# Three edits together: order of GpSimd's last scatters, one block for both expert stages, and the products beside the last eight delta rows

## The diff under test

Retention's last units put each scatter between GpSimd's masks and roots instead of behind them, and one placement moves ahead of a residual. The two expert stages become one block with shared buffers: no barrier and no clearing of semaphores between them; the second stage's first gather waits for the scatters and for `tabled`, and the store of `fa` is waited for at the end. In the last eight delta rows the Wfc products are cut in two halves each and spread over five waves; the Wproj product, the reciprocal and the keeping of group g move from the end of row g's step into the next row's, ahead of its gate product, with another PSUM tile as target for six of the seven groups; and `prepare` moves from ahead of the first wave to behind the last one.

```diff
@@ retention, GpSimd
-                    if u < GROUPS:
-                        mask(u, 0)
-                    if 0 <= r < GROUPS:
-                        gate_root(r)
...
+                    if u >= GROUPS - 1:
+                        for b in range(GB):
+                            if u < GROUPS:
+                                mask(u, b)
+                            if b == 0 and u < GROUPS:
+                                gate_root(r)
+                            if b == 1 and u < GROUPS:
+                                norm_root(n)
+                            scatter(nc, pool, g, dram, q, b)
+                            if b == 0 and u == GROUPS:
+                                gate_root(r)
+                            if b == 1 and u == GROUPS:
+                                norm_root(n)
+                            if b == 1 and u == GROUPS + 1:
+                                gate_root(r)
+                        continue
@@ retention, VectorE
+                    if u == GROUPS:
+                        gate_place(nc, dve, ch, g, c, u - 3, seen[:, 64:64 + 2 * GB * NE])
                     if normed:
                         residual(n)
...
-                    if 0 <= u - 3 <= GROUPS - 3:
+                    if 0 <= u - 3 < GROUPS - 3:
@@ experts: field_basis and combine_first
         sp.dma_start(dram["fa"], e[:]).then_inc(stored, 16)
+
+    def sync_end(sp):
         sp.wait_ge(stored, 16)
...
-        all_scattered(pool, g)
...
         field_sync(sp)
-        sp.wait_ge(loaded_2, 16 * NE)
+        sp.wait_ge(tabled, 1)
+        all_scattered(sp, g)
...
         field_tensor(pe)
+        pe.wait_ge(g["placed"], GROUPS)
+        pe.wait_ge(exps, 1)
...
         tile_tables(nc, ch, g, w, c)
+        dve.sem_inc(tabled, 1)
         field_vector(dve)
+        dve.wait_ge(loaded_2, 16 * NE)
@@ one block
             @block.sync
             def _(sp):
-                tile_sync(sp)
-                mix_sync(sp)
+                sync_1(sp)
+                mix_sync_1(sp)
+                sync_2(sp)
+                mix_sync_2(sp)
+                field_stored(sp)
...
@@ delta rule, PE
-    FILL, FED = [0, 2, 4, 10, 14, 16], [0, 2, 3, 4]
+    FILL, FED = [0, 2, 4, 10, 14, 16], [0, 1, 2, 5, 7, 8]
...
+        def result(g):
+            return w_ps[:].rearrange("p h t -> p (h t)") if g < RING - 2 else fc_ps[HT - 1]
...
+                def feed(r, g, halves):
+                    for half in halves:
+                        j, cols = half // 2, slice(half % 2 * GT // 2, (half % 2 + 1) * GT // 2)
...
+                        last = nc.tensor.matmul(fc_ps[j][:, cols], w["Wfc"][:, j * D:(j + 1) * D], slot(g)[0][:, cols], start=True, stop=True)
...
                     for i in range(2):
                         project_v(r, i)
+                    if g is not None and g > 0:
+                        project_back(g - 1)
...
-                        if g is not None and wave in FED:
-                            feed(r, g, FED.index(wave))
+                        if g is not None and wave < len(FED) - 1:
+                            feed(r, g, range(FED[wave], FED[wave + 1]))
...
                     output(before, range(2, H))
-                    if g is not None:
+                    if g == RING - 2:
                         project_back(g)
@@ delta rule, VectorE
+                    if g is not None and g > 0:
+                        inverse_mean_square(g - 1)
                     scale_v(r)
...
-                    if g is not None:
-                        prepare(g)
+                    if g is not None and g > 0:
+                        keep_group(g - 1)
...
                     for wave in range(WAVES):
                         solve(r, wave)
...
+                    if g is not None:
+                        prepare(g)
...
-                    if g is not None:
-                        inverse_mean_square(g)
...
-                    if g is not None:
+                    if g == RING - 2:
+                        inverse_mean_square(g)
                         keep_group(g)
```

More of the change, by code:

```diff
@@ L456, in _ @@
                     n, r, q = u - 1, u - 2, u - 4
-                    if u < GROUPS:
-                        mask(u, 0)
-                    if 0 <= r < GROUPS:
+                    if u >= GROUPS - 1:
[14 more added lines that the diff above has]
+                        continue
+                    mask(u, 0)
+                    if 0 <= r:
                         gate_root(r)
-                    if u < GROUPS:
-                        mask(u, 1)
-                    if 0 <= n < GROUPS:
+                    mask(u, 1)
+                    if 0 <= n:
                         norm_root(n)
@@ L467, in _ @@
                     for b in range(GB):
-                        if 0 <= q < GROUPS:
+                        if 0 <= q:
                             scatter(nc, pool, g, dram, q, b)
-                        if u < GROUPS and b in (0, 2):
+                        if b in (0, 2):
                             mask(u, 2 + b // 2)
@@ L846, in tiles_first @@
     xT = m.sb("xT", [128, 2, SLOTS])
-    h1 = m.sb("h1", [128, 2, HT, SLOTS])
-    h2 = m.sb("h2", [128, 2, HT, SLOTS])
+    hid = m.sb("hid", [128, 2, 2 * HT, SLOTS])
+    h1, h2 = hid[:, :, 0:HT, :], hid[:, :, HT:, :]
     y = m.sb("y", [128, YS, 2, D])
@@ L1180, in vector, with tiles_second @@
         tile_tables(nc, ch, g, w, c)
+        dve.sem_inc(tabled, 1)
         field_vector(dve)
[L1183 to L1194, removed]
-                tile_sync(sp)
-                mix_sync(sp)
[L1198 to L1219, removed]
-    HT, XR, WR, AR, YS = 4, 4, 4, 6, 3
[L1221 to L1232, removed]
+        dve.wait_ge(loaded_2, 16 * NE)
+    return (yt, g["pairs"][:].rearrange("p a b c r -> p (a b c r)")), field_sync_end, sync, tensor, scalar, vector, gpsimd
+def tiles_second(nc, m, w, c, dram, kept):
+    HT, XR, WR, AR, YS = 4, 4, 4, 6, 3
+    xg, aim, mine, one, total, wt, xT, y = (kept[name] for name in ("xg", "aim", "mine", "one", "total", "wt", "xT", "y"))
+    xT_ps, h_ps, y_ps = kept["xT_ps"], kept["h_ps"], kept["y_ps"]
+    h = kept["hid"]
     gathered = [m.sem(f"gathered{i}") for i in range(XR)]
@@ L1336, in tiles_second, with combine_second @@
     return ([h_ps[0][:].rearrange("p a b -> p (a b)"), h_ps[1][:].rearrange("p a b -> p (a b)")], stored, YS), sync, tensor, scalar, vector, gpsimd
-def combine_second(nc, m, w, c, dram, turn_ps, stored, YS):
+def combine_second(nc, m, w, c, dram, yt, spare, turn_ps, stored, YS):
     YR = 3
[L1341 to L1344, removed]
+    rows = spare[:, 0:2 * GT].rearrange("p (n b d) -> p n b d", n=2, b=GB)
+    x2T = spare[:, 2 * GT:4 * GT].rearrange("p (n t) -> p n t", n=2)
+    none = spare[:, 4 * GT:5 * GT]
     loaded = [m.sem(f"loaded{i}") for i in range(YR)]
@@ L1404, in _ @@
             def _(sp):
-                tile_sync(sp)
-                mix_sync(sp)
+                sync_1(sp)
[3 more added lines that the diff above has]
+                field_stored(sp)
             @block.tensor
             def _(pe):
-                tile_tensor(pe)
-                mix_tensor(pe)
+                tensor_1(pe)
+                mix_tensor_1(pe)
+                tensor_2(pe)
+                mix_tensor_2(pe)
             @block.scalar
             def _(act):
-                tile_scalar(act)
+                scalar_1(act)
+                mix_scalar_1(act)
+                scalar_2(act)
             @block.vector
             def _(dve):
-                tile_vector(dve)
-                mix_vector(dve)
+                vector_1(dve)
+                mix_vector_1(dve)
+                vector_2(dve)
+                mix_vector_2(dve)
             @block.gpsimd
             def _(pool):
-                tile_gpsimd(pool)
+                gpsimd_1(pool)
+                mix_gpsimd_1(pool)
+                gpsimd_2(pool)
 def field_attention(nc, w, c, dram):
@@ L2367, in attend, with turn_output @@
                     last.then_inc(s["o_made"], 1)
-                def turn_output(r, i):
+                def turn_output(r, i, g=None):
                     pe.wait_ge(s["o_done"], r.n * 2 + i + 3)
+                    if i == 0 and g is not None and g > 0:
+                        pe.wait_ge(s["y_kept"], g)
                     if i == 1:
@@ L2384, in output @@
                         last.then_inc(s["wo_made"], 1)
[L2386 to L2393, removed]
+                def feed(r, g, halves):
+                    for half in halves:
+                        j, cols = half // 2, slice(half % 2 * GT // 2, (half % 2 + 1) * GT // 2)
+                        if half == 0:
+                            pe.wait_ge(late_in, LATE)
+                            pe.wait_ge(s["mlp_in"], g * 32 + 32)
+                        if half % 4 == 0:
+                            pe.wait_ge(s["ad_kept"], r.n * 2 + j // 2 + 1)
```

(21 more changed lines are left out.)

34 lines of the change are left out of this document (15 added, 19 removed).

## The program it belongs to

```python
# layer 0
x = x + retention(cond(x))                     # 16 heads of 8
x = x + ffn(cond2(x))                          # two mixtures of 8 experts, the best 2 for each token:
    # cond2: relu(x W1) -> relu(. W2) -> W3;  ffn: gelu(x W1) W2, routed again on cond2's output
# layer 1
a = field_attention(x)                         # uses fa = softmax(fp @ pe), fp from the condition
for each of the 32 batches:                    # "rows": gated delta rule, 8 heads, 128 steps,
    S = alpha*S; S += k (v - k S) beta; o = q S   # here as triangular solves over blocks of 32
    o = rms_norm(o) * w * silu(gate); h = o @ Wo
x3 = x + h;  y = relu(rms_norm(x3) @ Wfc)**2 @ Wproj;  x3 = x3 + y
x = x3 + last_ffn(rotate(x3))                  # rotation by quaternions, quantised weights
```

## Where the time went without the edit

| | |
|---|---|
| time, median of 3 runs | 1981.84 us (1981.5 to 1981.86) |
| the profiled execution's own time | 1993.04 us |
| its span in the trace | 1990.9 us |
| granted TensorE clock, mean | 0.904 |
| busy: PE, PE weight load | 82%, 58% of the span |
| busy: DVE (VectorE), ACT (ScalarE), POOL (GpSimd) | 63%, 54%, 44% |

### Profiler output for the unedited kernel

The page is one execution under the profiler, slowest core; times in us unless marked ns, Lnnn a source line. Parts: engine busy times, 40 slices in busy tenths (PEclk is TensorE's granted clock), DMA queues, the critical chain, the costliest instruction groups (busy, mean ns, idle before and its releaser), DMA issues. The chain is left out here.

```text
span 1990.9 us, 43080 instructions
## 1 busy us (share of the span) xinstructions
PE 1642.5 (82%) x15379; PEld 1160.8 (58%) x15379; DVE 1258.4 (63%) x3287; ACT 1067.8 (54%) x3158; POOL 875.8 (44%) x1094
## 2 busy tenths in 40 slices
PE   0899719993359966999976899999999999899887
PEld 0354408982249953666645777777777776445533
DVE  7587634544344556887855767777777776466566
ACT  0353304441124424988943467777777777666543
POOL 0235654665546631443430876706244260622243
PEclk9997759995569976999988999999999999999988
DMA  2930014323112242000002322231222223120001
GB/s 66 397 108 23 26 42 120 107 71 118 39 53 71 74 137 99 33 21 26 24 28 77 83 63 64 58 77 39 75 51 72 60 54 82 44 51 30 16 12 42
DMA packets 157896, 136.14 MB, mean 68 GB/s; under 512 B 90005, under 2 KB 130262, under 8 KB 155542
## 3 DMA queue, kind: packets, MB, share of 16 engines
q1 hardware_dynamic: 148630, 115.09, 19.6%
q0 software_dynamic: 9088, 18.70, 2.9%
HBM read 77.17 MB, written 56.54 MB: 67 GB/s over the span
## 5 line engine op out<-in xcount | busy, mean ns | idle before, releaser
L829 POOL DMA_INDIRECT y<-moe_y,moe_aim x156 | 177.4, 1137 | 149.4 <-DVE moe_y L1322 62.7
L2725 DVE TENSOR_TENSOR delta_sv<-delta_sv,delta_zp 32x256 f32<-32x256 f32 x384 | 161.3, 420 | 118.6 <-PE delta_zp L2358 111.0
L1782 ACT ACTIVATE field_p<-field_sp,field_nm 128x128 f32<-128x128 f32 x512 | 180.3, 411 | 0.8 <-DVE field_nm L1866 0.7
L2642 POOL TENSOR_TENSOR delta_dd<-delta_dd,delta_prod 128x30 f32<-128x30 f32 (+11 forms) x270 | 154.8, 573 | 21.2
L2640 POOL TENSOR_TENSOR delta_prod<-delta_ll,delta_dd 128x30 f32<-128x30 f32 (+11 forms) x270 | 150.5, 557 | 21.2
L2635 POOL TENSOR_TENSOR delta_dd<-delta_ll,delta_minus 128x1024 f32<-128x1024 f32 (+1 forms) x9 | 24.2, 2687 | 298.4 <-DMA delta_ll<-lanes 298.4
L2358 PE MATMUL delta_zp<-delta_sv,delta_ct 128*32 128x128 f32 x1536 | 121.6, 279 | 11.3 <-DVE delta_sv L2725 10.9
L1782 ACT ACTIVATION_READ_ACCUMULATOR field_p<-field_sp,field_nm 128x1 f32 x512 | 128.4, 251 | 0.0
L2709 DVE SCALAR_TENSOR_TENSOR delta_la<-delta_xp,delta_ck,delta_dc 128x256 f32<-128x256 f32 x256 | 107.6, 476 | 5.9 <-PE delta_xp L2316 4.2
L2358 PEld LDWEIGHTS delta_zp<-delta_sv,delta_ct 128*32 128x32 f32 x1536 | 69.8, 109 | 70.3 <-DVE delta_sv L2725 35.8
L1294 ACT ACTIVATE moe_h<-moe_hp,moe_wt 128x256 f32<-128x256 f32 x156 | 64.1, 471 | 83.7 <-PE moe_hp L1267 83.7
(11 more groups left out here) (567 smaller groups left out, 4476.9 us busy)
## 6 DMA issues: line engine op xcount, KB each, us to landing
delta_al<-alpha SPq DMA_DIRECT2D x33, 512.0 KB
pairs<-c_none SPq DMA_DIRECT2D x16, 1032.0 KB, 16.4
moe_xg<-pairs SPq DMA_DIRECT2D x78, 129.0 KB
moe_yt<-y SPq DMA_DIRECT2D x16, 512.0 KB, 4.7
w_E<-in_E_dram SPq DMA_DIRECT2D x1, 4624.0 KB, 36.3
w_E<-in_E_dram SPq DMA_DIRECT2D x8, 578.0 KB
lanes<-delta_la SPq DMA_DIRECT2D x256, 16.0 KB, 1.5
delta_di<-inverses SPq DMA_DIRECT2D x64, 64.0 KB, 2.3
```

The source lines that it names most:

```text
L829: nc.gpsimd.indirect_dma_start(results, bass.IndirectOffsetOnAxis(ap=aim[:, t % AR, j:j + 1], axis=0), y[:, t % YS, j, :], None).then_inc( ...
L1782: last = nc.scalar.activation(p[:, slot, h, :], s_ps[i][:, k, :], ACT.Exp, bias=nm[:, slot, h:h + 1], accum_out=zs[:, slot, h:h + 1])
L2642: last = nc.gpsimd.tensor_tensor(dd[lanes, a + 1:, 0:a], dd[lanes, a + 1:, 0:a], pr, ALU.subtract)
L2725: nc.vector.tensor_tensor(sv[rows, two, :], sv[rows, two, :], z_ps[2 * pair // HH][rows, at, :], ALU.subtract).then_inc(s["z_kept"], 1)
```

## Expected

The prediction took the three edits' stages to follow each other, so their shares add: expert stages 6.5, retention's tail 2, late delta rows 14, sum 22.5 us; 21 taken for collisions gives 1961 us, range 1952 to 1973.

## On the chip

The edit saved 1.7% of the run time.

The changed kernel takes 1948.81 us (median of 4 runs, 1942.69 to 1949.56) against 1981.85 us of the kernel before (4 runs): ratio 0.9828, 95% interval 0.9810 to 0.9846. All ratios in this document leave out three executions at a much lower granted clock: one of the kernel before (2159.82 us) and one each of two kernels with parts of the change (2850.21 and 1993.9 us).

The account below looks back on a forecast made before the run.

Parts of the forecast that it names:

- this sum for the late rows: Last eight delta rows: 1.5 us in each of six rows, preparations 3, first row's wait 2; together 14 us.
- The expert stages in one block: Between the two expert stages: second stage's first gather can start near 565.5 instead of 571.97 us, 6.5 us saved.
- The 2.4 us taken for the landing: Expert stages: estimated landing of the first routing's last scatter, about 2.4 us, which remains before the second stage's first gather.
- Retention's tail: End of retention on GpSimd: new order fills idle gaps of 2.21 and 1.95 us ahead of two roots; 2 us gain.
- The forecast delay of the roots: Retention's tail on GpSimd: roots and masks wait for up to two scatters, which delays the last group.
- The late rows' turn: Late delta rows: moved product and reciprocal let ct start about 3 us earlier; about 1.5 us stay in six rows.
- The halves of the feeds change little: Late delta rows: cutting the Wfc products fed between waves into halves changes little; no us given.
- The preparations: Late delta rows: preparations, such as the 1.77 us product of weights, no longer hold up first waves; 3 us over all rows.
- the wait on GpSimd's addition: First late delta row: its wait on GpSimd's addition, some 2 us, is hidden by the change.
- The other side: Late rows: product and reciprocal delay the gate product fully in seven rows, 25 us lost, 1998 us; chance of slower 0.03.
- the 2.5 us of the prediction: Late delta rows: idle time of only some 2.5 us ahead of the gate product and scale_v, where moved work now stands.

## Review

### Why the forecast had the way and the order right and the size too small

The change made the kernel 33 us faster (1981.85 to 1948.81 us), and 21 us were forecast, with 1952 us as the lower bound. The main cause of the gain is the last eight delta rows: with that edit alone the kernel took 1954.65 us against 1980.17, ratio 0.9881 (0.9858 to 0.9904), that is 23.6 us. The prediction gave it 14. The step that failed is this sum for the late rows. It put the halves of the Wfc products at nothing, and they are worth 4.6 us alone (1.8 to 7.3) and 5.6 in place (23.6 with them, 18.0 without; 5.1 by the traces). The other 4 us were not timed apart; the traces show them in the turn between rows (1.8 us a row and not 1.5), in the first two rows (some 9 us together, where the sum had 5 and the preparations' share) and in the last row, which the sum left out.

**The expert stages in one block: right.** The prediction said that of the time between the last scatter and the first gather of the second stage only the scatter's landing remains, 6.5 us saved. The gap fell from 8.9 to 2.2 us, and the edit alone measured 7.9 us (5.1 to 10.5). The 2.4 us taken for the landing came without a row; the changed kernel's trace has 2.3.

**Retention's tail: the small size was right, the number isn't settled.** 2 us were forecast. By the means of the traces the edit brings the next stage forward by 3.4 us; timed alone it gave 0.8 us (-2.2 to 3.6). The forecast delay of the roots is there too, 1.3 to 1.8 us each.

**The late rows' turn: mechanism right, size too small.** (ct is VectorE's first product of a new row, the waves are the six steps of its solve, the outputs follow them.) The step was: ct can start 3 us earlier, and half of it goes again because the Wproj product and the reciprocal now stand ahead of the gate product, so that 1.5 us stay in each of six rows. In a steady row (the third with a group beside it) the traces show:

| from .. to | before | late rows edited | |
|---|---|---|---|
| ct .. first wave | 6.51 us | 7.87 us | +1.4 |
| first .. last wave's end | 9.77 us | 8.96 us | -0.8 |
| last wave .. outputs | 4.62 us | 2.76 us | -1.9 |
| outputs .. next ct | 3.97 us | 2.61 us | -1.4 |
| the row | 24.87 us | 22.21 us | -2.7 |

The turn gave 3.2 us, as said, and 1.4 went again, so 1.8 us stayed where 1.5 were forecast. What failed is the account of the rest: the 1.5 us per row left out the wave trains (0.8 us more in each row), and it was multiplied by six where the last row gives more, too: its outputs start 19.4 us after its ct and not 22.1. How much of that 2.7 us reaches the end varies: from that ct to the end the traces have 131.2 to 132.5 us with the old rows and 128.0 to 131.3 with the edited ones.

**"The halves of the feeds change little": wrong.** The feeds are the Wfc products between the waves, cut in two halves each. Alone they gave 4.6 us (1.8 to 7.3). A Wfc product of 512 columns takes 1.12 us of TensorE. Behind the first wave VectorE subtracts one piece only, 0.41 us, and was done 0.5 us before the next wave could start behind the product; behind the fifth it was done 0.5 us ahead, too. A half (0.70 us) fits, and a row's waves are 0.8 us shorter where nothing else holds up the first one.

**The preparations: right in size only because of what else was moved.** VectorE's preparations of the last layer's weights moved from ahead of the first wave to behind the last. The prediction gave them 3 us because they no longer hold up first waves, as if that were theirs alone. Moved alone they gave nothing (+1.8 us, -1.0 to +4.6). In the old order most of them cost nothing beside TensorE's gate product, and where they did, the time was given back: the wide Wfc product then stood in the way of the second wave, and behind the last wave the preparations pushed back the reciprocal, which still stood ahead of the outputs. With the reciprocal moved ahead of the first wave VectorE is busy without a gap up to that wave, and leaving the preparations there costs 5 to 7 us by the traces (11 by the timed kernels, with wide intervals). The prediction costed each part against the old order; two parts that change places in one engine's list have to be costed in the new one. The same trial the other way round: the whole edit of the late rows with the reciprocal in its old place gave 11.7 us and not 23.6.

**The first two rows: too small.** The prediction took 2 us for the wait on GpSimd's addition. These rows took 28.1 and 27.6 us in the trace of before, against 24.9 of a steady one, and 22.9 and 22.3 with the late rows edited. Behind the wait (VectorE 2.8 us) TensorE had no matmul for 3.8 us, and then its granted clock was lowered. The view of stretches of the kernel before shows it; columns: stretch, length, busy us of PE, PEld, DVE, ACT and POOL with their instructions, granted clock, DMA share, GB/s.

```profile
1730.60:1734.40 3.80, 0.00 (x0) 0.00 (x0) 1.24 (x4) 3.09 (x5) 1.26 (x1) 0.87 0.14 53
1734.40:1738.20 3.80, 3.78 (x5) 1.25 (x6) 1.43 (x5) 1.05 (x2) 0.00 (x0) 0.50 0.00 0
```

A clock of 0.50 is the lower level, 1.2 GHz, and in it the gate product of 1.98 us took 3.78. The Trainium skill (TensorE: Matmul & The Clock Gate, What's actually happening) describes that an idle TensorE falls to half its clock; this trace agrees, with 3.8 us idle and the 0.50 behind them. With the edited order TensorE has work there, and the same place in the row runs at 1.00. But how much of the loss an execution shows differs: the old order took 52.4 to 55.7 us for the two rows in three traces, the edited one 43.7 to 45.2 in four, some 9 us less where the steady rows give 2.7 each. The edited order is not free of such falls. In its first row, which has no moved work yet, TensorE idles 2.4 us ahead of the gate product, before and after the change; in the changed kernel's trace the clock is 0.55 behind that and the product takes 3.60 us, in the trace of the same rows with retention's tail left out it is 1.00 and the product takes 1.98. The share of the addition alone stays open, because putting it ahead of GpSimd's inverses only made the Wproj product wait instead.

**A warning from the profile.** The profiled execution of before was 11 us above its median, with a first combine 13 us longer than in any other trace, also of kernels with the same combine. "Issue" as the cause of a wait only says that the profile names none: of the 44 us so marked there, some 23 stand in the other traces as well, most of them as waits for VectorE. The difference of the two profiled spans, 50 us, would have made the expert stages look like a gain of 19 us; timed alone they gave 7.9.

**The other side.** That the moved work would delay the gate product in full and end at 1998 us did not happen: the 3.6 us product and the 3.35 us reciprocal ran where the engines had waited for ScalarE, VectorE for 2.6 us and TensorE for 1.5 (the 2.5 us of the prediction are VectorE's alone), and the first wave came 1.4 us later. Part of those 1.4 us may be neither's: VectorE's product on the values, which follows the reciprocal, takes 0.75 to 1.5 us in the edited rows and took 0.69 before, beside an addition of GpSimd (see the last section). No run separates this.

### What to carry to other kernels

Cost the parts of an edit in the order that the whole edit makes: moving a long operation away can open idle time that makes a second move worth something, and fill other idle time so that what stayed there starts to cost. Beside a ping-pong of two engines, work for a gap should be cut to the length of that gap; here halves of a 1.12 us product gave 0.8 us in each row of six waves where the first wave was on time, and 0.4 where it was late. Before reading a stage's gain from two traces, look at the same stage in a trace of an unchanged one: here an untouched combine and an untouched field stage differed by 13 and 6 us between executions.

### What the runs showed of the hardware

A VectorE product of 128x512 f32 from two operands in SBUF takes 0.69 us, and 1.23 us where a GpSimd addition of 1.27 us had started 0.6 us earlier (1728.97 and 1728.39 us in the changed kernel's trace): it ends about 0.5 us behind the end of the other. In the six rows of that trace with moved work that product takes 0.76 to 1.48 us, depending on how long before it the addition started, and each time it ends 0.54 to 0.56 us behind the addition. The Trainium skill (SBUF — State Buffer, Summary: rules for kernel authors) says that of a VectorE operation with two SBUF inputs and a GpSimd one that reads SBUF, the second to issue blocks until the first has finished; the times agree with that. In the kernel before, the 1.77 us product of weights started 0.06 us behind such an addition; behind the last wave, without one, it takes 0.68 us.

An untouched stage, the field attention, takes 297.1 to 297.3 us in five traces and 299.8 to 302.9 us in nine, with TensorE busy for 261.8 us in the one case and up to 267.5 in the other by the same 2,260 matmuls. What goes with it is the granted clock: its mean over the stage is 0.913 or 0.914 in the five and 0.894 to 0.904 in the nine. The five stand at the lower level, 1.2 GHz, for 51.5 us in all, the nine for 57.5 to 64.0, and each of the nine has a stretch of 6.8 us of it where the five have none. The view of stretches at the same place of the stage (columns as in the view of the first two rows above), first in the kernel with the tail left out (302.8 us), then in the one with the late rows alone changed (297.3 us):

```profile
931.00:941.00 10.00, 10.00 (x94) 7.26 (x94) 8.69 (x16) 9.97 (x48) 6.83 (x7) 1.00 0.07 26
941.00:947.80 6.80, 6.80 (x44) 3.35 (x43) 2.54 (x7) 5.70 (x32) 3.71 (x6) 0.50 0.00 0
```

```profile
934.69:944.69 10.00, 10.00 (x94) 7.29 (x94) 8.67 (x17) 9.97 (x49) 6.73 (x7) 1.00 0.07 26
944.69:951.49 6.80, 6.76 (x84) 3.44 (x80) 5.51 (x11) 6.21 (x35) 4.12 (x7) 1.00 0.10 39
```

Ahead of this fall the matmuls filled TensorE for 10 us, in both traces alike, so idle time is not what told the two executions apart. What did was not found.
